# Four row statistics under one root and one shift, candidate sums split in three, and a new instruction order

### What is the reference?

```python
x = x + xattn0(layernorm(x), ctx)   # a: 16 heads of 8, with RoPE
x = x + ffn0(layernorm(x))          # b: product-key experts
x = x + xattn1(layernorm(x), ctx)   # c: 16 heads, keys at strides 1, 2, 4, 8
x = x + ffn1(layernorm(x))          # d: int8 product

# ffn0, for each of 8 heads
inv = rsqrt(mean(x * x) + EPS); x_norm = x * inv * norm_w
s1 = top_k(sim[0], 16); s2 = top_k(sim[1], 16)      # of 32 keys each
final = top_k(s1[:, None] + s2[None, :], 16)        # of 256 pair sums
hidden = gelu(x_norm @ expert_down[idx]) * relu(final)
out = sum(hidden * expert_up[idx])

# ffn1
lhs_scale = max(abs(lhs)) / 127; q = clip(round(lhs / lhs_scale), -127, 127)
out = (q @ q_rhs) * lhs_scale * rhs_scale
```

### What was edited?

The four layers' means and variances lie in one tile. One VectorE addition makes four variances, one GpSimd power four roots, and one VectorE operation three shifts. Layer b's factor of its second norm moves into the weights. ScalarE centres the rows of layer d, with the sign turned, and the sign is turned back in the factor. GpSimd's candidates come in three parts with a signal each; the eight first maxima read 30 pairs and 8 sums with the other side's first, which VectorE adds. Head 5's sums take one operand from PSUM and go to a tile of their own. PSUM places are given out anew, and the order of all engines' loops is new, with layer d's result one step earlier.

```diff
+    def together(t):
+        of = [i for i, r in enumerate((t + 1, t, t - 2, t - 4)) if 0 <= r < TILES]
+        return of[0], of[-1] + 1
...
# ScalarE
+            def centred_d(t):
+                act.wait_ge(S["d_aggr"], t + 1)
+                wait(act, S["d_s1"], t - 1)
+                normalise(d_y[:, t % 2, :], x3[:, t % NX3, :], -1.0, mean_var[:, t % 2, 3, 0:1]).then_inc(S["d_y_ready"], 1)
...
# GpSimd
             def roots(t):
-                of = [i for i, r in enumerate((t + 1, t, t - 2)) if 0 <= r < TILES]
...
-                pool.tensor_tensor(abc_r[:, t % 2, lo:hi], abc_var[:, t % 2, lo:hi], neghalf[:, lo:hi], ALU.pow)\
-                    .then_inc(S["abc_rstd"], 1)
-            def root_d(t):
-                pool.wait_ge(S["d_var"], t + 1)
-                pool.tensor_tensor(d_r[:, t % 2, 1:2], d_r[:, t % 2, 0:1], neghalf[:, 0:1], ALU.pow)\
-                    .then_inc(S["d_rstd"], 1)
+                lo, hi = together(t)
+                pool.wait_ge(S["variances_ready"], t + 2)
...
+                pool.tensor_tensor(rstd[:, t % 2, lo:hi], variance[:, t % 2, lo:hi], neghalf[:, lo:hi], ALU.pow)\
+                    .then_inc(S["rstd_ready"], 1)
-            def candidates(t):
+            def pairs_of_largest(t):
                 pool.wait_ge(S["b_t1"], t + 1)
                 wait(pool, S["b_c2"], t)
...
+                last.then_inc(S["b_pairs_ready"], 1)
+            def pairs_of_first(t):
...
+            def pairs_of_second(t):
...
                 pool.wait_ge(S["b_t2"], t + 1)
...
# VectorE
+            def variances(t):
+                lo, hi = together(t)
...
+                dve.tensor_tensor(variance[:, t % 2, lo:hi], mean_var[:, t % 2, lo:hi, 1], epsilon[:, lo:hi], ALU.add)\
+                    .then_inc(S["variances_ready"], 1)
+            def shifts(t):
+                lo, hi = together(t)
+                hi = min(hi, 3)
+                if lo < hi:
+                    dve.wait_ge(S["rstd_ready"], t + 2)
+                    dve.scalar_tensor_tensor(shift[:, t % 2, lo:hi], mean_var[:, t % 2, lo:hi, 0], -1.0,
+                                             rstd[:, t % 2, lo:hi], ALU.mult, ALU.mult).then_inc(S["shifts_ready"], 1)
+            def first_again(t):
+                dve.wait_ge(S["b_t1"], t + 1)
+                top = b_top[:, :, :].rearrange("p (h a) k -> p h a k", a=2)
+                dve.tensor_tensor(b_cand[:, :, NCAND:NCAND + TOP // 2], top[:, :, 0, :],
+                                  top[:, :, 1, 0:1].to_broadcast([P, EH, TOP // 2]), ALU.add).then_inc(S["b_again_ready"], 1)
             def pairs_first(t):
-                dve.wait_ge(S["b_cand_ready"], t + 1)
+                dve.wait_ge(S["b_pairs_ready"], 3 * t + 1)
+                dve.wait_ge(S["b_again_ready"], t + 1)
                 for h in range(EH):
-                    last = dve.max(b_ctop[:, h, 0:8], b_cand[:, h, :])
+                    last = dve.max(b_ctop[:, h, 0:8], b_cand[:, h, 2 * NKEY:NCAND + TOP // 2])
             def pair_sums_here(t, h):
                 dve.wait_ge(S["b_sim_ready"], t + 1)
-                place_of_weights(t, h)
+                sim = sim_at.rearrange("p (h k) -> p h k", k=NKEY)
                 dve.tensor_tensor(
-                    b_w[:, h % NW, :].rearrange("p (i j) -> p i j", j=NKEY),
-                    b_sim[:, t % 2, 2 * h, :].unsqueeze(2).to_broadcast([P, NKEY, NKEY]),
+                    b_here[:, t % 2, HERE.index(h), :].rearrange("p (i j) -> p i j", j=NKEY),
+                    sim[:, 2 * h, :].unsqueeze(2).to_broadcast([P, NKEY, NKEY]),
```

More of the change, by code:

```diff
@@ L31 @@
 BLOCKS = [(0, 2, 7), (2, 2, 4), (4, 4, 2)]
-NCAND = 2 * NKEY + sum(a * b for _, a, b in BLOCKS)
+NPAIR = sum(a * b for _, a, b in BLOCKS)
+NCAND = 2 * NKEY + NPAIR
 EPS = 1e-5
+EPS_B, FACTOR_B = EPS * EPS / (1.0 + EPS), (1.0 + EPS) ** -0.5
 QMAX = 127.0
@@ L136, in build @@
         unused = sb("unused", [P, 2])
+        mean_var = sb("mean_var", [P, 2, 4, 2])
+        variance = sb("variance", [P, 2, 4])
+        rstd = sb("rstd", [P, 2, 4])
+        shift = sb("shift", [P, 2, 3])
         a_x = sb("a_x", [P, NX, P])
@@ L599, in _ @@
[L599 to L610 removed]
+            turn(6)
@@ L643, in _ @@
+            warm(4, by=("b_gelu", 2))
+            rows_a(2, by=("c_kbd_ready", 2))
             experts(0, 0, (1,))
+            project_a(2, by=("a_ptcopy", 7))
             experts(0, 1)
-            scores(2, by=(("a_exp", 6), ("c_v_ready", 1), ("a_rope_ready", 3)))
+            rows_b(1, by=("a_rope_ready", 3))
+            similarities(1, by=("x1_ready", 2))
+            experts(0, 2)
+            scores(2, by=(("a_exp", 6), ("b_xst_ready", 2), ("b_here_ready", 2)))
             values_a(2, by=("a_ot_ready", 2))
-            weights(2, 0, by=("c_kbd_ready", 2))
@@ L682, in _ @@
-            experts(1, 2)
-            values_a(3, by=("a_ot_ready", 3))
-            experts(1, 3)
-            experts(1, 4)
-            for s in range(5, STEPS):
-                at(s - 5, queries_c)
-                at(s - 6, output_rows_c)
-                at(s - 4, experts, 5)
+            for s in range(5, STEPS):
+                at(s - 5, experts, 5)
+                at(s - 3, weigh, 3)
+                at(s - 5, experts, 6)
+                at(s - 3, heads_back_a)
+                at(s - 5, values_c)
+                at(s - 5, experts, 7, (0,))
+                at(s - 3, output_rows_a)
+                at(s - 5, experts, 7, (1,))
+                at(s - 6, weights_c, 0)
+                at(s - 3, output_a)
+                at(s - 5, feed_forward)
+                at(s - 3, keys_c)
+                at(s - 4, hidden, 0)
+                at(s - 6, weights_c, 1)
+                at(s - 6, weigh_c, 0)
+                at(s - 4, hidden, 1)
+                at(s - 3, rows_b)
+                at(s - 6, weigh_c, 1)
+                at(s - 2, rows_a)
+                at(s - 3, similarities)
+                at(s - 4, experts, 0, (0,))
+                at(s - 8, rows_d)
+                at(s - 2, project_a)
+                at(s - 4, experts, 0, (1,))
+                at(s - 5, rows_c)
+                at(s - 2, values_a)
+                at(s - 6, output_rows_c)
+                at(s - 5, queries_c)
+                at(s - 6, output_c)
+                at(s - 4, experts, 1)
+                at(s - 2, scores)
+                at(s - 4, experts, 2)
+                at(s - 4, experts, 3)
@@ L951, in _ @@
-            gelu(1, 1)
-            normalise_b(2)
-            normalise_a(3)
-            take_rows_a(3)
-            load_table(1, ACT.Exp)
-            take_rows_b(2)
-            take_similarities(2)
-            normalise_c(0)
-            for s in range(5, STEPS):
-                at(s - 8, scaled_d)
+            for s in range(5, STEPS):
+                at(s - 3, take_values_a)
+                at(s - 3, exps, 0)
+                at(s - 3, exps, 1)
+                at(s - 3, take_weights, 0)
+                at(s - 3, exps, 2)
+                at(s - 3, take_weights, 1)
+                at(s - 3, exps, 3)
+                at(s - 3, take_weights, 2)
+                at(s - 3, take_weights, 3)
+                at(s - 3, take_heads_a)
+                at(s - 6, exps_c, 0)
+                at(s - 5, take_values_c)
+                at(s - 3, take_output_a)
+                at(s - 6, exps_c, 1)
+                at(s - 6, take_weights_c, 0)
+                at(s - 4, load_table, ACT.Gelu)
+                at(s - 3, spread_keys_c)
+                at(s - 6, take_weights_c, 1)
+                at(s - 3, normalise_b)
+                at(s - 2, normalise_a)
+                at(s - 8, scaled_d)
+                at(s - 4, gelu, 0)
+                at(s - 3, take_rows_b)
+                at(s - 4, gelu, 1)
+                at(s - 7, centred_d)
+                at(s - 2, take_rows_a)
+                at(s - 3, take_similarities)
+                at(s - 5, normalise_c)
+                at(s - 8, take_rows_d)
+                at(s - 4, load_table, ACT.Exp)
@@ L1415, in _ @@
             mean_a(0)
-            var_a(0)
-            shift_a(0)
+            variances(-1)
+            shifts(-1)
             first_copies()
+            rotate_a(0)
+            stats_a(1)
             turned(0)
             turned(1)
+            largest(0, 0)
+            largest(0, 1)
+            largest(0, 2)
             turned(2)
+            largest(0, 3)
             turned(3)
+            stats_a(2)
+            mean_a(1)
             turned(4)
-            stats_a(1)
-            rotate_a(0)
-            mean_a(1)
-            largest(0, 0)
-            stats_a(2)
-            stats_a(3)
-            largest(0, 1)
+            columns()
             scaled_keys()
-            largest(0, 2)
-            largest(0, 3)
-            var_a(1)
             turned(5)
@@ L1438, in _ @@
             heads_a(0)
+            turned(7)
             add_x1(0)
@@ L1441, in _ @@
             mean_b(0)
-            var_b(0)
-            shift_a(1)
-            shift_b(0)
```

(124 more changed lines are left out.)

589 lines of the change are left out of this document (216 added, 373 removed).

### Where does the old version spend its time?

One profiled execution on the slowest core, in us unless ns is written; L12 is line 12 of the kernel. 1 busy time (PEld: TensorE's weight loads), 2 busy tenths in 40 slices (PEclk: granted clock), 3 DMA queues, 4 the chain that ended last, 5 costly groups with the idle time before them and its releaser, 6 DMA issues.

```text
span 1021.3 us, 24268 instructions
## 1 busy us (share of the span) xinstructions
PE 901.0 (88%) x7420; PEld 722.0 (71%) x7420; DVE 928.9 (91%) x3675; ACT 729.0 (71%) x2242; POOL 714.6 (70%) x499
## 2 busy tenths in 40 slices
PE   7777999999899999989999999899899988999886
PEld 6556777777777777777777777777777777777674
DVE  3698999999999999999999999999999999999973
ACT  2664777777777777777777777777777777777343
POOL 1467478787777887777778787777787777779530
PEclk8999899999999999999999999999999999999795
DMA  5000000000000000000000000000000000000000
GB/s 149 7 6 7 6 3 5 7 7 9 10 10 9 2 9 9 10 10 9 10 7 4 10 10 9 10 9 10 3 8 10 10 9 9 5 1 4 4 4 14
DMA packets 20400, 11.21 MB, mean 11 GB/s; under 512 B 3888, under 2 KB 20016, under 8 KB 20144
## 3 DMA queue, kind: packets, MB, share of 16 engines
q1 hardware_dynamic: 19024, 8.08, 2.9%
q10 hardware_dynamic: 1248, 1.57, 0.5%
HBM read 7.54 MB, written 2.10 MB: 9 GB/s over the span
## 4 chain that ended last, share of the span: by engine, by line
POOL 43%; DVE 40%; issue 8%; PE 6%; ACT 2%; DMA 0%; DVEq 0%; ACTq 0%; POOLq 0%
POOL b_sum L1042 25%; DVE b_w L1302 12%; DVE b_crest L1261 5%; POOL b_cand L1063 4%; DVE b_ctop L1267 4%; POOL b_cand L1053 4%; DVE b_ctop L1255 4%; DVE b_cg L1309 4%; POOL a_qkt L1032 3%; DVE b_w L1285 3%; POOL abc_r L1021 3%; POOL b_cand L1060 2%; DVE a_rope L1192 2%; POOL d_r L1026 1%; DVE a_nmax L1197 1%
## 5 line engine op out<-in xcount | busy, mean ns | idle before, releaser
L1042 POOL TENSOR_TENSOR b_sum<-b_sim 128x1024 f32<-128x1024 f32 x224 | 495.0, 2226 | 73.6 <-DVE b_w L1302 73.6
L1302 DVE SCALAR_TENSOR_TENSOR b_w<-b_sum,b_thr 128x1024 f32<-128x1024 f32 x224 | 301.2, 1346 | 0.0
L457 PE MATMUL H<-const,b_w 128*128 128x128 f32 x2048 | 275.9, 279 | 11.9 <-DVE b_w L1302 11.9
L457 PEld LDWEIGHTS H<-const,b_w 128*128 128x128 f32 x2048 | 234.3, 144 | 43.5 <-issue 22.9
L1032 POOL TENSOR_TENSOR a_qkt<-a_rope 128x256 f32<-128x256 f32 x32 | 51.6, 1613 | 158.6 <-DVE a_rope L1192 158.6
L869 ACT ACTIVATE c_p<-SC,c_nmax 128x128 f32<-128x128 f32 (+3 forms) x512 | 110.7, 352 | 14.1 <-DVE c_nmax L1340 14.1
L782 ACT ACTIVATE a_p<-SC,a_nmax 128x128 f32<-128x128 f32 x256 | 69.8, 384 | 36.7 <-DVE a_nmax L1197 36.7
L751 ACT ACT_TABLE_LOAD x64 | 82.1, 1283 | 1.1
L467 PE MATMUL PT<-up_sb,b_cg 128*128 128x128 f32 x512 | 66.7, 283 | 0.8 <-DVE b_cg L1309 0.8
L448 PE MATMUL H<-b_xst,down_t 128*128 128x128 f32 x512 | 67.4, 275 | 0.0
L467 PEld LDWEIGHTS PT<-up_sb,b_cg 128*128 128x128 f32 x512 | 62.7, 195 | 2.3 <-issue 1.1
(11 more groups left out here) (177 smaller groups left out, 2235.5 us busy)
## 6 DMA issues: line engine op xcount, KB each, us to landing
a_x<-in_x_dram SPq DMA_DIRECT2D x32, 64.0 KB, 2.0
out_dram<-d_out SPq DMA_DIRECT2D x32, 64.0 KB, 1.8
a_ctx<-in_ctx_dram SPq DMA_DIRECT2D x64, 8.0 KB, 1.6
raw<-in_L_ffn_wq_dram ACTq DMA_DIRECT2D x1, 1024.0 KB, 6.4
a_ctx<-in_ctx_dram SPq DMA_DIRECT2D x32, 32.0 KB, 1.9
a_ctx<-in_ctx_dram SPq DMA_DIRECT2D x32, 16.0 KB, 1.6
raw<-n_L_ffn_expert_down_dram SPq DMA_DIRECT2D x1, 512.0 KB, 5.2
up_sb<-in_L_ffn_expert_up_dram SPq DMA_DIRECT2D x1, 512.0 KB, 5.1
```

The source lines that it names most:

```text
L457: last = pe.matmul(H[:, c * P:(c + 1) * P], b_w[:, h % NW, c * P:(c + 1) * P], ident, start=(h == 0 and c % 4 == 0), stop=(h == EH - 1), i ...
L1042: pool.tensor_tensor(b_sum[:, (len(THERE) * t + k) % NS, :].rearrange("p (i j) -> p i j", j=NKEY), b_sim[:, t % 2, 2 * h, :].unsqueeze(2). ...
L1302: dve.scalar_tensor_tensor(b_w[:, h % NW, :], of, b_thr[:, t % 2, h:h + 1], of, ALU.is_ge, ALU.mult)\
```

### What were the times without the change?

| | |
|---|---|
| time, median of 3 (lowest to highest) | 1020.98 us (1019.07 to 1021.61) |
| the profiled execution | 1023.08 us, its span 1021.3 us |
| VectorE (DVE) busy | 928.9 us, 91% |
| TensorE (PE) busy | 901.0 us, 88% |
| ScalarE (ACT) busy | 729.0 us, 71% |
| GpSimd (POOL) busy | 714.6 us, 70% |
| chain that ended last | POOL 43%, DVE 40%, issue 8%, PE 6% |

### Did it help?

Run time went down by 3.8%.

The changed kernel takes 982.32 us (median of 4 runs, 977.97 to 983.86) against 1020.46 us (1019.07 to 1021.61), a ratio of 0.962 with a 95% interval of 0.9586 to 0.9654. The profiled execution took 983.12 us with a span of 981.3 us, 40.0 us less than before.

The account below looks back on a forecast made before the run. VectorE was taken to bound the steady stretch, with TensorE close behind. Work (0.9 us) and waits (0.8) gave 1.7 us a step, 1.2 net over 30 steps, 36 us: 985 us forecast, range 966 to 1008.

Parts of the forecast that it names:

- VectorE sets the pace: Steady stretch: VectorE busy 478.8 of 500 us, a step 29.29 us; TensorE's 454.1 us put a floor of about 26.6.
- a net 1.2 us: Each steady step: 0.9 us of work plus 0.8 of waits, 1.7 us, cut to 1.2 net as TensorE nears its limit.
- start and drain change nothing: Before and after the steady stretch: their order changes too, but they were counted as nothing.
- 0.9 us a step: VectorE work removed: variances, shifts and centring 0.5 to 0.6 us, first maxima 0.5, less about 0.15 for one addition.
- 0.8 us of 1.17 a step: VectorE waits: 0.74 us for the root, 0.43 for GpSimd's candidates; two thirds expected back.
- a give-back of 0.5: Each step: the new order gives back some of 1.7 us with TensorE near its limit, leaving 1.2 net.
- the one given: VectorE's 0.43 us wait for GpSimd's candidates: the first maxima no longer need all of them.
- 36 us was forecast: Steady part: 1.2 us net a step over 30 steps.
- The way to the other side: VectorE stalls 1.5 us for similarities, ScalarE's centring delays them half a microsecond more: about 1030 us; slower 0.08.

### Why was the prediction right?

The prediction was 985 us in a range of 966 to 1008, with 0.88 for faster; measured were 982.3 us, 3.8% less than before. It said that VectorE sets the pace, that less work there and fewer waits shorten each of some 30 steps by a net 1.2 us, and that start and drain change nothing. The mechanism held, and the sum came out in part by luck: two errors in it cancel, as told below.

**VectorE bounds the steady stretch: held, with TensorE close behind.** VectorE was busy 96% of it before and 97% after, TensorE 91% and 96%. With the first maxima put back over 94 candidates, the changed kernel took 997.4 us, 0.6 us a step more, for 0.34 us of work; the head weights took 0.13 us more and a wait for TensorE's scores 0.14.

**The main cause of the gain is the work taken from VectorE.** With three cuts undone (the maxima over 94 candidates, separate variance and shift operations, layer d centred on VectorE), the new order kept and one wait added that holds GpSimd's pair sums back until VectorE has clipped layer d's rows, the kernel took 1026.4 us, 1.0039 of the kernel before (1.0014 to 1.0064). Its step was mostly 29.37 us against 29.42 before and 28.22 with the cuts. So in the new order the cuts are worth 44 us (1026.4 - 982.3), and the order, PSUM places, shared root and PSUM operand together nothing on balance. Of the 44 us, 9 are seven longer steps in which VectorE waits for the similarities. The cuts were not run in the old order, so it is not shown that they would have given as much there.

**Its size: 0.9 us a step was forecast, and the timelines show 0.94.** The maxima go from 1.27 to 0.80 us and the added sums take 0.13; the small operations of the variances and shifts give 0.41 us where they were put back; centring 0.19. The sum of the durations is not the whole: the step differs by 1.14 us (29.36 to 28.22). The other 0.20 us are the head weights that read GpSimd's sums, seven a step, which take 9.59 us in all with the cuts undone and 9.39 with them. VectorE's idle time is nearly the same, 0.79 and 0.74 us. Of the three cuts only the maxima were undone without a collision (15 us); two kernels with the same collision differ by 15.0 us for the split variances and shifts; centring has its duration alone.

**The waits: 0.8 us of 1.17 a step was forecast to come back, and to this belonged a give-back of 0.5.** Here two steps were off and cancelled. Both old waits are gone in full (0.74 us for the root, 0.43 us for the candidates), but 0.63 us of new ones stand in the changed kernel, 0.41 for TensorE ahead of a reciprocal and 0.22 ahead of the shared variance; and the head weights that read GpSimd's sums take 0.25 us more a step. VectorE's idle time fell by 0.48 us. Together 0.94 + 1.17 - 0.63 - 0.25 = 1.23 us, against 1.19 measured. The candidates' wait also went for another reason than the one given. That the first maxima need only part of them brought nothing: in the changed kernel's trace GpSimd had the last part done at 500.01 us and the maxima began at 504.86, and with all parts waited for no such wait came back. It was the order that removed it.

**Start and drain "counted as nothing": missed.** They gave 5.2 and 5.9 us of 40.0. The steady part gave 29.0 us, where 36 us was forecast, since 1.2 us was multiplied by 30 steps and only the 25 gaps from the 7th to the 32nd rotation of layer a have the full difference. One error is 7 us too much, the other 11 us too little, so that 36 forecast stands beside 40.0 of span. With the three cuts undone and the wait added, the 7th rotation came at 183.15 us and 98.0 us lay behind the 32nd: the shorter start went with the cuts (182.86 before, 177.70 changed), the shorter drain stayed with the order (103.5 before, 97.6 changed).

**The way to the other side was real, and nearer than its chance of 0.08 says.** It was forecast as VectorE arriving before the similarities. In the changed kernel they are written at 515.25 us and read from 515.31, and with the three cuts undone VectorE did wait for them, in seven of 25 steps. What tips the kernel over is another thing, which the prediction did not have: which of VectorE and GpSimd goes first where they meet. In the changed kernel VectorE starts head 1's weights (its 1024 pair sums compared with the threshold and kept) at 513.01 and GpSimd its next pair sums at 513.03, and GpSimd waits. Moving the clipping of layer d's rows, one operation of 0.22 us, behind those weights made it last 1.93 us and the kernel 1033.8 us, 1.0102 of the kernel before. Centring layer d on VectorE ahead of them made the weights last 2.93 us, not 1.28. In that trace head 5's sums were then late, TensorE stood idle for 1.99 us, its granted clock fell to 0.50 (1.2 GHz) for over 5 us, and the kernel took 1092.4 us; how this loss follows from the collision is read from the trace and not tested. With all three cuts undone, one wait on GpSimd that restores the order of the two turned 1075.9 us into 1026.4. In the kernel before VectorE goes first in the same way (at 527.50, GpSimd at 527.52), so the gain does not come from this; it was kept by it.

The Trainium skill has this in "SBUF — State Buffer", section "Who interferes with whom": VectorE's second pair of ports is shared with GpSimd as an exclusive lock, taken by a VectorE instruction in a two-port mode or, against a GpSimd instruction that reads SBUF, by one with two SBUF inputs, and the one that issues second blocks until the first is done. The traces agree: the weights (two SBUF inputs) and the 128-column tensor_scalar waited, and a tensor_reduce (0.29 us) and head 5's sums with one input in PSUM (1.21 to 1.22 us) did not, while GpSimd's sums ran.

What stays open: why the similarities come late in 7 of the 25 steps of the run with all three cuts undone and the wait added, and not in the others. And the shared root, the new PSUM places and the PSUM operand of head 5's sums were not run one by one; only their sum with the order is measured. What in the order shortens the drain was not tested either.

### What carries over to other kernels?

Where one engine is busy 96% of a steady stretch, count what leaves it by the spacing of starts, not by mean durations. The sum comes near and is a little low: here 0.94 us reckoned and 1.14 measured a step, the other 0.20 us being the head weights, which took longer with the old work back. Before moving any small operation of VectorE in such a kernel, look at what GpSimd starts within the next microsecond: an operation of 0.2 us that comes second waits for all of GpSimd's. If a tuned order rests on starts 0.02 us apart, a wait on GpSimd that fixes who goes first keeps the race out of the next comparison.

### What did the runs show of the hardware?

- A GpSimd addition of 1024 columns takes 1.91 us alone. A VectorE operation that came behind its start took 2.93 to 3.00 us (head 1's weights, alone 1.28) or 1.93 to 1.95 us (the clipping and the centring of layer d's rows, alone 0.22 and 0.28). Which of them goes first was decided where the recorded starts differ by 0.01 to 0.02 us, and recorded order does not tell it: VectorE was 0.01 us ahead at 418.41 and still waited.
- A tensor_scalar of one column (0.16 to 0.17 us at 505.70 and 507.79, in two of the variants) did not wait while GpSimd's sums ran; one of 128 columns did.
- One collision a step cost from 51.5 us (0.22 us of work moved by one place) to 110 us (the centring moved to VectorE). The dearer one went with more idle time of TensorE and a lower clock: over 300 to 800 us the granted clock averaged 0.99 in the one and 0.90 in the other.
- The power operation on GpSimd took 0.86 us for 3 columns, 0.56 us for 1 and 1.02 us for 4: one for all four layers costs less than two.
